# A fused attention and mixture-of-experts kernel: later gathers, and a token-tile transpose moved between two groups of matmul passes

### What does this kernel compute?

```python
xn = _layernorm(x)                                   # (1, 2048, 128)
# attention
qkv = einsum('bsm,qhkm->qbhsk', xn, w_qkv)           # 16 heads, d_k = 8
probs = softmax(where(causal, Q @ K.T / sqrt(d_k), -inf))
s = (probs @ V, heads side by side) @ w_o.T
# experts: 8, F = 512, two per token with jittered routing weights wte
for e in range(8):
    h = silu(xn @ w1[e].T) * (xn @ w3[e].T)
    out = out + wte[:, e:e + 1] * (h @ w2[e].T)
x = x + s * silu(out)
```

### Which lines change?

In GpSimd's stream, the wait for the stores of `slot_y` (`ffn.pool`) and the first gather move from the start of the attention units to unit 12, so that the 32 gathers belong to units 12 to 43 and no longer to units 0 to 31. In a feed-forward step, the transpose of the next token tile (`tensor.transpose` of `xg`, with its three waits) moves from behind the three passes of the third matrix to between those of the first and of the third. The other engines' code is the same.

```diff
--- before.py
+++ after.py
@@ -145,6 +145,7 @@
 
 MAX_END = 0.85
 FIRST_UNIT = 5
+GATHER_FROM = 12
 
 
 def unit_shares():
@@ -473,10 +474,11 @@
                 cut_maxima(0, s)
 
             cut_maxima(0, NC - 1)
-            ffn.pool(pool)
             for n, (g, c, j) in enumerate(ALL_UNITS):
-                if n < 2 * NT:
-                    fin.gather(pool, route, slot_y, n)
+                if n == GATHER_FROM:
+                    ffn.pool(pool)
+                if 0 <= n - GATHER_FROM < 2 * NT:
+                    fin.gather(pool, route, slot_y, n - GATHER_FROM)
                 for k in range(*SHARE[n]):
                     it = ITEMS[k]
                     if it[0] == "block" and k == last_block(it[1], it[2] // TC):
@@ -1121,14 +1123,16 @@
                 pe.wait_ge(self.w_ok, E)
             pe.wait_ge(self.t_ok, s)
             self.wait(pe, self.h_ok, s - 2)
-            for w, done in ((0, self.u1_mm), (1, self.u3_mm)):
-                self.three_passes(psS[:, 2 * b + w, :], self.xT_high[:, b, :], self.xT_low[:, b, :], w, first
-                                  ).then_inc(done, 1)
+            self.three_passes(psS[:, 2 * b, :], self.xT_high[:, b, :], self.xT_low[:, b, :], 0, first
+                              ).then_inc(self.u1_mm, 1)
         if self.live(s, 0):
             pe.wait_ge(self.x_in[s % 3], s // 3 * 16 + 16)
             self.wait(pe, self.t_ok, s)
             self.wait(pe, self.y_ok, s - 3)
             nc.tensor.transpose(self.turned(psO), self.xg[:, s % 3, :], ident[:, :]).then_inc(self.t_mm, 1)
+        if self.live(s, 1):
+            self.three_passes(psS[:, 2 * b + 1, :], self.xT_high[:, b, :], self.xT_low[:, b, :], 1, first
+                              ).then_inc(self.u3_mm, 1)
         if self.live(s, 2):
             pe.wait_ge(self.h_ok, s - 1)
             self.wait(pe, self.ht_ok, s - 2)
```

### Where does the old version spend its time?

One profiled execution on the slowest core, in us unless ns is written; L12 is line 12 of the kernel. 1 busy time (PEld: TensorE's weight loads), 2 busy tenths in 40 slices (PEclk: granted clock), 3 DMA queues, 4 the chain that ended last, 5 costly groups with the idle time before them and its releaser, 6 DMA issues.

```text
span 674.4 us, 10894 instructions
## 1 busy us (share of the span) xinstructions
PE 615.6 (91%) x3859; PEld 282.2 (42%) x3859; DVE 476.8 (71%) x1194; ACT 363.6 (54%) x503; POOL 141.0 (21%) x204
## 2 busy tenths in 40 slices
PE   4939969999999888699999999999999999999996
PEld 2612126777777752223334333224333324332343
DVE  7589957566656316268887787887878888776674
ACT  2510323434434466256766766766766666777763
POOL 5347794000000002706110000000000003330110
PEclk9755568999999999579999999999999999999998
DMA  7469510111111132201111010102000000202011
GB/s 233 150 209 298 162 31 20 41 33 40 40 36 36 32 110 97 66 24 48 57 35 66 31 37 1 52 19 67 20 18 3 18 0 25 47 1 55 1 33 31
DMA packets 38333, 39.22 MB, mean 58 GB/s; under 512 B 4314, under 2 KB 31130, under 8 KB 38090
## 3 DMA queue, kind: packets, MB, share of 16 engines
q1 hardware_dynamic: 29498, 27.78, 13.5%
q10 hardware_dynamic: 6736, 6.56, 3.2%
q0 software_dynamic: 2048, 4.20, 2.1%
HBM read 23.58 MB, written 14.84 MB: 57 GB/s over the span
## 4 chain that ended last, share of the span: by engine, by line
PE 75%; DVE 6%; POOL 5%; issue 4%; ACT 4%; DMA 3%; SPq 2%; DVEq 0%; POOLq 0%; ACTq 0%
PE psO L766 18%; PE psM L726 16%; PE psS L744 16%; PE psO L1151 6%; POOL slot_x L994 4%; PE psS L1108 4%; ACT probs L560 3%; PE psS L1109 3%; PE psS L1110 3%; PE psM L1138 2%; DVE junk L641 2%; PE psS L747 2%; DMA slot_y<-ff_y 2%; POOL W L1247 1%; PE psM L681 1%
## 5 line engine op out<-in xcount | busy, mean ns | idle before, releaser
L560 ACT ACTIVATE probs<-psS 128x1024 f32<-128x1024 f32 (+3 forms) x320 | 269.9, 895 | 136.1 <-PE psS L744 76.0
L638 DVE TENSOR_REDUCE mpart<-psM 128x1 f32<-128x512 f32 x384 | 245.5, 685 | 43.4 <-PE psM L726 42.4
L726 PE MATMUL psM<-K,Q 72*128 72x512 bf16 (+3 forms) x640 | 215.7, 382 | 16.1 <-DVE mpart L641 8.6
L744 PE MATMUL psS<-Q,K 75*128 75x512 bf16 (+3 forms) x640 | 176.9, 354 | 8.0 <-ACT probs L560 7.1
L766 PE MATMUL psO<-probs,VA 128*16 128x512 f32 (+3 forms) x1280 | 144.9, 525 | 0.0
L641 DVE CUSTOM_DVE_ANT_0 junk<-psM,causal 128x128 bf16<-128x128 f32 (+3 forms) x256 | 113.3, 487 | 38.2 <-PE psM L726 37.1
L726 PEld LDWEIGHTS psM<-K,Q 72*128 72x128 bf16 x640 | 56.7, 99 | 181.3 <-DVE mpart L638 81.8
L744 PEld LDWEIGHTS psS<-Q,K 75*128 75x128 bf16 x640 | 60.6, 99 | 68.9 <-ACT probs L560 26.3
L1192 ACT ACTIVATE probs<-psS 128x512 f32<-128x512 f32 x39 | 23.4, 599 | 74.2 <-PE psS L1110 74.2
L450 POOL CAST msplit<-mfull 128x16 bf16<-128x16 f32 x16 | 3.2, 200 | 252.4 <-DVE mfull L647 252.4
L1165 DVE TENSOR_TENSOR ff_xT_low<-psO,ff_xT 128x128 fp32r<-128x128 f32 x39 | 11.4, 292 | 58.1 <-ACT ff_xT L1196 58.1
(11 more groups left out here) (160 smaller groups left out, 519.4 us busy)
## 6 DMA issues: line engine op xcount, KB each, us to landing
K<-kparts SPq DMA_DIRECT2D x16, 288.0 KB
Q<-qparts SPq DMA_DIRECT2D x16, 288.0 KB
attn_raw<-xnT SPq DMA_DIRECT2D x12, 256.0 KB, 2.2
slot_x<-zeros SPq DMA_DIRECT2D x1, 2496.0 KB, 12.6
ff_xg<-slot_x SPq DMA_DIRECT2D x39, 64.0 KB, 1.9
slot_y<-ff_y SPq DMA_DIRECT2D x39, 64.0 KB, 1.5
W<-w1T ACTq DMA_DIRECT2D x1, 2048.0 KB, 17.3
W<-w3T ACTq DMA_DIRECT2D x1, 2048.0 KB, 12.3
```

Source lines behind the costliest of these rows:

```text
L560: nc.scalar.activation(probs[:, q % 2, 2 * p:2 * p + 2, 0:w], psS[:, 2 * p:2 * p + 2, 0:w], ACT.Exp, scale=SCALE).then_inc(s_exp, 1)
L638: nc.vector.tensor_reduce(out=mpart[:, h, i, c:c + 1], in_=bank, axis=AX.X, op=ALU.max).then_inc(m_red, 1)
L726: nc.tensor.matmul(bank[:, 0:w], Q[b][0:SK, i // TC, h, i % TC * P:(i % TC + 1) * P], K[b][0:SK, c, h, 0:w], start=True, stop=True).then_i ...
L744: last = nc.tensor.matmul(psS[:, h, 0:w], K[b][0:SKM, j // TC, h, j % TC * P:(j % TC + 1) * P], Q[b][0:SKM, c, h, first:CW], start=True, s ...
```

### How long did it take before?

| | before |
|---|---|
| median of three runs | 671.9 us (669.55 to 678.86) |
| profiled execution, own time | 676.16 us |
| its span in the trace | 674.4 us |
| TensorE busy | 615.6 us (91%) |
| VectorE busy | 476.8 us (71%) |
| ScalarE busy | 363.6 us (54%) |
| GpSimd busy | 141.0 us (21%) |
| mean granted TensorE clock | 0.925 |

### Did it help?

The edit saved 2.8% of the run time.

The changed kernel took 652.43 us (median of 4 runs, 650.64 to 656.14) against 671.21 us for the kernel before: a ratio of 0.972, with a 95% interval of 0.964 to 0.980. Its profiled execution took 656.14 us, with a span of 654.4 us, 20.0 us less than the 674.4 us of before.

The account below looks back on a forecast made before the run. It took GpSimd's in-order stream to bound the start of attention and a saturated TensorE the feed-forward steps: 671.9 - 8.8 (idle gap) - 9 (clock) + 1 (steps) = about 655 us, between 647 and 664 us.

Parts of the forecast that it names:

- the likeliest case: Whole kernel: faster by over 2%, chance 0.76, against 0.21 for within 2% and 0.03 for slower.
- the gap behind the gathers: Start of attention: TensorE idles while GpSimd issues eight gathers before cutting ready maxima; moving them to unit 12 saves 8.8 us.
- TensorE's clock: After that idle time, 20 us of work at half speed; clock should stay full, giving back about 10, counted as 9 us.
- the feed-forward steps: 39 steps of 3.55 us: TensorE saturated, so order of work matters little; +1 us in the sum.
- the last steps: End of feed-forward, where the second matrix waits some 0.3 us: the earlier transpose and its copy give perhaps -2 us.
- The costs that were forecast: Each feed-forward step: transpose close behind VectorE's copy of y, weight load less well hidden, maybe 0.1 us a step: +3 us.
- The strongest way to a slower kernel: Each of 39 feed-forward steps waits 0.6 us for the copy of y or an exposed weight load: 23 us back, 678 us.

### Why was the prediction right in its total and wrong in two of its three terms?

The time was forecast at 655 us (647 to 664) and measured at 652.4 us; the likeliest case, faster by over 2%, came true. The sum had three terms: -8.8 us for the gap behind the gathers, -9 us for TensorE's clock, +1 us for the feed-forward steps. In the first pair of traces the last two were off by 6.7 us and by 9.9 us in opposite directions, so that the total came out close partly by luck.

**The main cause.** Two changes gain about as much as each other. Attention no longer waits behind eight gathers, and the feed-forward steps are shorter. With only the gathers moved, the kernel took 659.3 us against 674.8 us; with only the transpose moved, 659.6 us against 674.8 us; with both, 652.3 us. In the first pair of traces the 20.0 us are 8.9 us of feed-forward steps, 8.8 us of the gap, and 2.3 us of clock; in a second pair of traces of the same two kernels, up to the turn behind the gap, 9.5, 9.1 and 7.1 us. The steps and the gap repeat, the clock's part does not.

**The gap: right.** TensorE stood 8.80 us because GpSimd, in order, issued eight gathers of about 1.3 us each before it cut maxima that had been ready at 262.90 us. After the change the cut starts as soon as the maxima stand, and the matmul of TensorE's turn has no idle time before it. GpSimd began the gathers only 2.4 us after the maxima, as it waited for the last stores of `slot_y`, which SyncE issued some 9 us after their data were ready and the last of which landed at 264.45 us. Over the whole span, TensorE's waits for the cuts fell from 10.1 to 1.3 us, so the later gathers hold nothing else back.

**The clock: right for the gathers alone, wrong for the sum.** The prediction said that the 20 us of work at half speed followed from the gap, and would give back 9 us. With only the gathers moved, the clock stayed at 1.00 from 240 to 280 us, and attention up to the next turn took 44.97 us instead of 53.57 us without the gap: 8.6 us. But every trace with a shorter feed-forward step has a half-speed stretch of its own near the start of attention, 3.4 to 13.7 us of work, and so has the kernel with the step lengthened to 3.93 us (6.6 us); the three traces with the step of before (two of the kernel before, one with the gathers alone) have none. In the profiled execution it took back 6.3 of the 8.6 us; in a second trace of the same kernel, 1.5 us. The prediction took the clock to depend on the gap only, and that step failed for the whole change. Why the stretch appears, and why the clock returned after 4.9 us of work when the transpose alone was moved, against 19.9 us in both traces of the kernel before, is not settled; the 10 us before the stretch hold no idle time over 0.75 us.

This is also why the halves do not add: 15.5 and 15.2 us alone, 22.5 us together. With the transpose alone, the gap falls from 8.80 to 7.44 us and the half-speed work from 19.9 to 8.3 us, so that 6.3 of the 15.6 us won up to the next turn are of the same lost time that the moved gathers save.

**The feed-forward steps: the largest miss of the prediction.** It said that TensorE is saturated there, so that the order of its work matters little, and counted +1 us: -2 us for the last steps, which have no blocks of maxima and visibly wait, and +3 us for 39 steps at 0.1 us (which would be +3.9 us, and the sum 656 us). Measured were -8.9 us. From the first of VectorE's 39 copies of y to the 31st, steps with blocks of maxima, about 7 us were won, and 1.4 us in the eight behind it, so that the last steps gave about what was counted, and the others did what was not foreseen. The profile has TensorE busy for 40.00 of 40.00 us from 150 to 190 us, both before and after, although the step fell from 3.59 to 3.41 us. The wait showed in its load unit. The turned token tile and the result of the second matrix share the bank psO, so the latter's first matmul waits until ScalarE and VectorE have read the tile, and its weight load with it: 4.7 us of idle time before the loads of that product in 11 steps, 0.42 us each, which the modelled ends of the matmuls hid. Three passes' head start for the transpose brings VectorE's read 0.34 us forward (it starts 1.77 us after the step's first pass and no longer 2.11 us). The product then starts 0.43 us after the blocks of maxima do and no longer 0.56 us, and as its first load runs ahead of it, its eight matmuls take 0.81 instead of 0.97 us up to the next step: 0.29 us together, of which the costs below take back some 0.1 us.

Two more runs show that it is the release of the bank and not the place of the transpose. With the transpose in its old place and the release made earlier (the low part of the tile left out, ScalarE's copy releasing the bank), the step fell to 3.28 us and the kernel took 658.9 us against 674.8 us. With the transpose in its new place and VectorE's read put behind its product, the step rose to 3.93 us, the product again started 0.20 us after VectorE's read, and the kernel took 673.2 us against 674.6 us. The first run also spares VectorE 0.29 us a step, but the second leaves VectorE its work and moves the step the other way.

The Trainium skill's page "PSUM — Partial Sum Buffer" (section "PSUM bank collisions raise a hardware error") states that two engines may not use one bank of the same partitions at once, whether or not their columns are the same; no run here shows a collision. The page "Perfetto Trace Analysis" of the Trainium skill (section "Identifying the Most-Contended Engine") calls the busy time of matmuls a bad measure of how near an engine is to its limit, and points to that of the weight loads. The trace agrees on the matmuls, busy 40.00 us of the 40 us in both kernels while the step fell by 5%. The loads were busy 31.18 us before and 32.19 us after; what gave the wait away was their idle time before one group.

**The costs that were forecast: about right.** The prediction set 0.1 us a step against the moved transpose, for a weight load less well hidden. The transpose's load does wait 0.27 us for VectorE's copy of y, but the transpose starts 0.26 us after the pass before it, when it had been 0.24 us. The third matrix's passes take 0.77 instead of 0.70 us up to the next work. The kernel with the transpose in its old place and the early release, which has neither cost, ran its step in 3.28 instead of 3.41 us. The strongest way to a slower kernel, a wait of 0.6 us a step, did not come.

### What carries over to other kernels?

An engine shown busy for the whole of a stretch can still be waiting: look at the idle time of TensorE's load unit before each group, and at what the matmul behind it waits for. Here a load whose matmul waited started 0.03 us ahead of it, and one whose matmul did not wait 0.21 us ahead. Where two results share a PSUM bank, put the matmul whose readers are slow first, so that its readers are done when the other result wants the bank. Keep long runs of GpSimd's indirect transfers out of the way of small operations that TensorE will need soon, and when two changes both touch the clock's losses, do not add their gains. Ask too when a transfer that such a stream waits for was issued: here the last stores left SyncE's queue some 9 us after their data were ready.

### What did the hardware show that was not expected?

- The time that the clock takes to return differs greatly: after gaps of 8.80 and 9.05 us TensorE did 19.9 us of unbroken work at 0.50 (1.2 GHz), after gaps of 7.44 and 7.05 us (in kernels with shorter feed-forward steps) only 4.9 and 4.4 us. What decides it is open.
- The clock fell to 0.50 after a stretch in which TensorE was busy 1.4 to 2.0 us of every 2 us (kernel after, from 238 us), and stayed at 1.00 after much the same in the kernel before and in that with the gathers alone.
- Work at half speed cost 0.43 to 0.46 us per us, not 0.5, as ScalarE and VectorE set the pace in part of it, which is an argument and was not tested.
